# Two-part fp32r queries and keys on the two row halves of TensorE, and value products 512 wide

## The chip, the cores and the metric

The kernel runs on one core of one Trainium2 chip. The metric is the device time of one execution in microseconds, as the median over the runs shown. TensorE (PE) multiplies, VectorE (DVE), ScalarE (ACT) and GpSimd (POOL) do the elementwise work and the reductions, SyncE (SP) issues every DMA. PEld in the profile is TensorE's weight load.

## The reference

Input `x` is 16 batches of 256 channels by 512 positions. The conditioning branch is an attention with 16 heads of 16 channels; its output (16 x 256 x 512) goes through a ternary-quantized gated feed-forward with an RMS norm and is added to `x`.

```python
def proj(W):
    y = jnp.einsum('oc,bct->bto', W, x)
    return y.reshape(B, T, H, Dh).transpose(0, 2, 1, 3)
Q, K, V = (proj(Wq), proj(Wk), proj(Wv))
att = jnp.einsum('bhqd,bhkd->bhqk', Q, K) * (1.0 / math.sqrt(Dh))
att = att + b[0]
m = mask[:, None, None, :]
att = att * m + (1.0 - m) * NEG_INF
att = jax.nn.softmax(att, axis=-1)
y = jnp.einsum('bhqk,bhkd->bhqd', att, V)
...
gate, up = jnp.split(gu, 2, axis=-1)
h = jax.nn.silu(gate) * up
hn = rms_norm(h)
return jnp.einsum('bsh,dh->bsd', hn, wq_p)
```

Weights of the feed-forward are quantized in groups of 64 to -1, 0 or 1 times the group's mean magnitude.

## The kernel before, in words

There are two phases. `attention` works through the 16 batches and quantizes the feed-forward's weights on the side; `feed_forward` then works through pairs of batches. The change lies in `attention` alone.

**Operands.** The products of queries and keys need more precision than bf16. So each query and key is split in three bf16 parts (ScalarE makes the first at L437, GpSimd the other two at L352 to L356), stored to DRAM (`store_parts`, L232) and loaded again (`load_side`, L239) so that six of the nine part products stand under each other along the contraction: 6 x 16 = 96 rows, then three rows for the mask's bias and, for the scores, three for the negated row maximum. A maximum product contracts 99 rows, a score product 102. One tile of each parity, `gu_n` and `qk_odd`, holds all 16 heads. `gu_n` later holds weights.

**Steps and units.** A batch has four steps, one for each group of four heads, and a step has eight units. In a step s three things go on at once: the row maxima of group s (16 products `mx_ps`, two in a unit, L746, each reduced by VectorE at L563), the scores of group s-2 (two products a unit into `sc_ps`, L715, exponentials on ScalarE at L464), and the value products of group s-2 or s-3 (`values`, L759: four heads on the four column strips of 32, fp32, half of the 512 queries in each unit). The four-unit lag is `AV_LAG`.

**Order and waits.** Every engine's order is written out by hand. TensorE's unit (`step`, L684) is: maximum, two scores, maximum, value products. The maxima alternate between two banks: product i waits until the reduction of product i-2 has been signalled (`max_done`). The scores alternate between two pairs of banks, held by ScalarE (`exp_done`). Behind some units stands a turn (`turns_of`): a query or key projection (`qk`, units 3, 6, 10, 13 of the batch's 32), a value projection (`v`, 21 and 27), a transpose of the collected maxima (`max`, 0, 8, 16, 24), a transpose of the output (`y`, 20, 23, 25, 26). VectorE has side work in its own order: copies of keys, the quantizer's sums and comparisons, the output's division.

**Queues.** SyncE issues in its written order: stores of the parts, reloads of the four groups of the next batch, the split maxima of each step (`load_max`, L260), weights. Batches 1 to 14 run in a loop of two.

Of the kernel before, what the change touches and what calls it, by code (L numbers as in the profile page):

```python
# [18 lines left out]
F32 = mybir.dt.float32  # L19
# [47 lines left out]
def attention(nc, x, mask, wq, wk, wv, b, w_gate_up, w_proj, parts_d, bias_d, y_d, wgu_d, wp_d, gu_n, gu_in):  # L67
    with ExitStack() as ctx:
# [7 lines left out]
        w_nat = sb("w_nat", [P, 3, CT, C])  # L76
# [5 lines left out]
        bias_p = sb("bias_p", [NB, 3, T], BF16)  # L82
# [5 lines left out]
        rest = sb("rest", [P, T])  # L88
        parts = sb("parts", [P, 2, 3, T], BF16)

        qk = (gu_n, sb("qk_odd", [P, 2, NH, T], BF16))
        shift_row = sb("shift_row", [3, T], BF16)
        zero = sb("zero", [P, 1])
# [3 lines left out]
        max_r = sb("max_r", [GH * TT, 2, P])  # L97
        max_p = sb("max_p", [GH * TT, 3, P], BF16)
        probs = sb("probs", [P, TT, GH, T])
        av_s = sb("av_s", [P, NG, T])  # L100
# [102 lines left out]
        def _(sp):  # L203
# [17 lines left out]
            for par in range(2):  # L221
                for side, row in enumerate((ROW_BIAS, ROW_MAX)):
                    sp.dma_start(qk[par][row:row + 3, side, :, :],
                                 shift_row[:, :].unsqueeze(1).broadcast_to([3, NH, T])).then_inc(shift_in, 16)
# [3 lines left out]
            def store_parts(batch, par, i):  # L228

                tile = 4 * batch + i  # L230
                wait(sp, qk_split, tile + 1, sp_passed)
                sp.dma_start(parts_d[par, i // 2, :, P * (i % 2):P * (i % 2) + P, :].rearrange("s c t -> c s t"),  # L232
                             parts[:, i % 2, :, :]).then_inc(parts_out[i % 2], 16)

            def load_side(par, side, g):
                order = (Q_PART, K_PART)[side]
                heads = slice(GH * g, GH * g + GH)
                for n in range(NPROD):
                    sp.dma_start(qk[par][DH * n:DH * n + DH, side, heads, :],  # L239
                                 parts_d[par, side, order[n]].rearrange("(h d) t -> d h t", d=DH)[:, heads, :]).then_inc(qkx_in[par][g], 16)  # L240

            def load_bias(batch, par, g):
                sp.dma_start(qk[par][ROW_BIAS:ROW_BIAS + 3, 1, GH * g:GH * g + GH, :],
# [915 lines left out]
```

## Time and profile before

| | |
|---|---|
| median of 3 runs | 1817.53 us (1816.84 to 1819.52) |
| profiled execution | 1820.88 us |
| its span | 1819.1 us |
| TensorE busy | 1733.7 us (95%), 10572 instructions |
| VectorE busy | 1034.3 us (57%) |
| ScalarE busy | 988.7 us (54%) |
| GpSimd busy | 787.0 us (43%) |
| granted clock, mean | 0.976 |

The attention ends at about 1077 us of the span; what follows is the feed-forward. Shares are of the whole span. A matmul's shown duration holds its way through the array as well as its streaming, so the distance between the starts of two neighbours is what one of them costs. In the 40 slices of the page VectorE stands at 7 or 8 tenths through the attention and at 2 or 3 in the feed-forward:

```profile
PE   3799999999999999999999989999999999999997
DVE  2778878778787788788788833232323232323232
ACT  2376777677677577667677764333333333333332
```

### The profile page before, as it was taken

Reading aid. Unit: us, or ns where it says so; the run is one execution under the profiler, and the core shown is the slowest. Engines: PE = TensorE matmul, PEld = TensorE weight load, DVE = VectorE, ACT = ScalarE, POOL = GpSimd, SP = SyncE. Lnnn points to the kernel's source line nnn. Section 1 sums busy time; section 2 is a strip of 40 time slices with the busy share of each in tenths; the row PEclk is TensorE's granted clock in tenths of the full one; section 3 lists DMA queues with packets and bytes.
Section 4 is the critical chain, followed back from the end, with each engine's and each line's share of the span. In section 5 each row is a group of like instructions: output and inputs, shape, how many; then the busy total and the mean of one; then the engine's idle time right before and its main releaser. Section 6 shows DMA issues by size and latency. Waiting matters only on the chain. (4 is left out here: it accounts for less than half of the span.)

```text
span 1819.1 us, 33645 instructions
## 1 busy us (share of the span) xinstructions
PE 1733.7 (95%) x10572; PEld 1002.7 (55%) x10572; DVE 1034.3 (57%) x1712; ACT 988.7 (54%) x1453; POOL 787.0 (43%) x850
## 2 busy tenths in 40 slices
PE   3799999999999999999999989999999999999997
PEld 2333434334333343344344337888888888888886
DVE  2778878778787788788788833232323232323232
ACT  2376777677677577667677764333333333333332
POOL 4455655555555466455456312333323232324221
PEclk9799999999999999999999999999999999999998
DMA  4344334334434423433342431001101010101010
GB/s 128 114 124 128 96 121 136 94 111 130 118 99 126 133 87 123 127 112 104 118 127 88 137 102 53 24 30 41 46 24 46 23 46 23 46 23 46 0 47 23
DMA packets 147452, 151.16 MB, mean 83 GB/s; under 512 B 22700, under 2 KB 126828, under 8 KB 147340
## 3 DMA queue, kind: packets, MB, share of 16 engines
q1 hardware_dynamic: 147340, 149.52, 26.4%
q8 instruction: 89, 1.46, 0.3%
q14 instruction: 23, 0.19, 0.0%
HBM read 100.17 MB, written 48.28 MB: 82 GB/s over the span
## 5 line engine op out<-in xcount | busy, mean ns | idle before, releaser
L563 DVE TENSOR_REDUCE neg_max<-mx_ps 128x1 f32<-128x512 f32 x1024 | 679.8, 689 | 198.8 <-PE mx_ps L746 193.6
L464 ACT ACTIVATE probs<-sc_ps 128x1024 f32<-128x1024 f32 x512 | 520.0, 1021 | 236.0 <-PE sc_ps L715 235.0
L955 POOL TENSOR_TENSOR ssq<-ssq,sq 128x512 f32<-128x512 f32 x120 | 168.0, 1400 | 451.6 <-ACT sq L1003 451.6
L759 PE MATMUL av_ps<-probs,vx 128*32 128x256 f32 x4096 | 329.8, 395 | 0.0
L1031 DVE TENSOR_TENSOR h<-up_ps,silu 128x512 f32<-128x512 f32 x128 | 88.5, 692 | 412.6 <-PE up_ps L1100 341.3
L746 PE MATMUL mx_ps<-gu_n 99*128 99x512 bf16 x512 | 197.3, 392 | 26.4 <-DMA gu_n<-parts_d 16.2
L746 PE MATMUL mx_ps<-qk_odd 99*128 99x512 bf16 x512 | 198.5, 393 | 21.7 <-issue 17.1
L1001 ACT ACTIVATE hh<-h 128x512 fp32r<-128x512 f32 x128 | 80.9, 632 | 254.2 <-DVE h L1031 254.2
L1100 PE MATMUL gate_ps<-yh,wgu 128*128 128x512 f32 x512 | 199.3, 389 | 1.2 <-POOL power L944 1.2
L1088 PE MATMUL out_ps<-wp,hh 128*128 128x512 f32 x512 | 200.1, 391 | 0.4 <-DVE hl L1035 0.4
L1088 PE MATMUL out_ps<-wp,hl 128*128 128x512 f32 x512 | 199.3, 389 | 0.0
L1100 PE MATMUL gate_ps<-yl,wgu 128*128 128x512 f32 x512 | 199.2, 389 | 0.0
L1100 PE MATMUL up_ps<-yh,wgu 128*128 128x512 f32 x512 | 199.2, 389 | 0.0
L1100 PE MATMUL up_ps<-yl,wgu 128*128 128x512 f32 x512 | 199.2, 389 | 0.0
L759 PEld LDWEIGHTS av_ps<-probs,vx 128*32 128x32 f32 x4096 | 81.6, 108 | 197.9 <-issue 168.0
L995 ACT ACTIVATE silu<-gate_ps 128x512 f32<-128x512 f32 x128 | 76.7, 599 | 194.8 <-PE gate_ps L1100 194.8
L352 POOL TENSOR_TENSOR rest<-qk_f,parts 128x512 f32<-128x512 f32 x64 | 74.3, 1160 | 205.1 <-ACT parts L437 204.9
L715 PE MATMUL sc_ps<-gu_n 102*128 102x512 bf16 x512 | 158.5, 391 | 0.0
L715 PE MATMUL sc_ps<-qk_odd 102*128 102x512 bf16 x512 | 152.8, 380 | 0.2
L1035 DVE TENSOR_TENSOR hl<-h,hh 128x512 fp32r<-128x512 f32 x128 | 88.7, 693 | 88.0 <-ACT hh L1001 88.0
L746 PEld LDWEIGHTS mx_ps<-gu_n 99*128 99x128 bf16 x512 | 49.3, 97 | 138.2 <-DVE neg_max L563 82.2
L746 PEld LDWEIGHTS mx_ps<-qk_odd 99*128 99x128 bf16 x512 | 50.0, 98 | 131.5 <-DVE neg_max L563 71.1
(102 smaller groups left out, 2385.7 us busy)
## 6 DMA issues: line engine op xcount, KB each, us to landing
parts_d<-parts SPq DMA_DIRECT2D x64, 384.0 KB, 2.5
gu_n<-parts_d SPq DMA_DIRECT2D x384, 64.0 KB
qk_odd<-parts_d SPq DMA_DIRECT2D x384, 64.0 KB
xs<-in_x_dram SPq DMA_DIRECT2D x16, 512.0 KB, 3.5
wf<-in_L_ffn_w_gate_up_dram SPq DMA_DIRECT2D x32, 256.0 KB, 3.0
y_d<-y_s SPq DMA_DIRECT2D x16, 512.0 KB, 3.3
yf<-y_d SPq DMA_DIRECT2D x16, 512.0 KB, 4.3
gu_n<-in_x_dram SPq DMA_DIRECT2D x8, 1024.0 KB, 7.4
```

The source lines that it names most:

```text
L464: act.activation(probs[:, k, 2 * half:2 * half + 2, :], sc_ps[j % 2][:, :, :], ACT.Exp).then_inc(exp_done, 1)
L563: dve.tensor_reduce(out=neg_max[:, par, i:i + 1], in_=mx_ps[i % 2][:, :], axis=AX.X, op=ALU.max, negate=True).then_inc(max_done, 1)
L715: last = pe.matmul(sc_ps[j % 2][:, h, :], qk[gpar][0:ROWS, 1, head, P * k:P * k + P], qk[gpar][0:ROWS, 0, head, :], start=True, stop=True)
L746: pe.matmul(mx_ps[i % 2][:, :], qk[par][0:ROW_MAX, 0, GH * st + h, P * q:P * q + P], qk[par][0:ROW_MAX, 1, GH * st + h, :], start=True, st ...
L759: last = pe.matmul(av_ps[32 * h:32 * h + 32, cols], vx[:, par, k, GH * g + h, :], probs[:, k, h, cols], start=(a == 0), stop=(k == TT - 1) ...
L955: pool.tensor_tensor(ssq[:, par, :], ssq[:, par, :], sq[:, f % 2, :], ALU.add).then_inc(ssq_done, 1)
L995: act.activation(silu[:, f % 2, :], gate_ps[f % 2][:, :], ACT.Silu).then_inc(silu_done, 1)
L1001: act.activation(hh[:, f % 2, :], h[:, f % 2, :], ACT.Copy).then_inc(hh_done, 1)
L1031: dve.tensor_tensor(h[:, f % 2, :], up_ps[f % 2][:, :], silu[:, f % 2, :], ALU.mult).then_inc(h_done, 1)
L1035: dve.tensor_tensor(hl[:, f % 2, :], h[:, f % 2, :], hh[:, f % 2, :], ALU.subtract).then_inc(hl_done, 1)
L1088: last = pe.matmul(out_ps[i][:, :], part[:, f % 2, P * i:P * i + P], wp[:, f, :], start=(f == 0 and part is hh), stop=(f == FT - 1 and par ...
L1100: last = pe.matmul(bank[f % 2][:, :], wgu[:, k, col + P * f:col + P * f + P], part[:, par, k, :], start=(k == 0 and part is yh), stop=(k = ...
```

## The change

Queries and keys are now split in two parts of fp32r (rounded fp32), and three part products are used: 48 rows, two of bias, two of maximum. So a maximum product contracts 50 rows and a score product 52. Even heads lie on partitions 0 to 63, odd heads on 64 to 127, and each product uses a tile of 64 rows by 128 columns of the array, at its upper or lower half. Consecutive maxima alternate between the halves, and the two scores of a unit come in the order odd, even. The value products are 512 wide and stand in even units only. The bytes of a load stay about the same; a side of a group is loaded by four DMAs instead of six, a tile of parts is stored by two instead of one, and the maxima of a step are loaded by four instead of three. GpSimd's split of a tile is one operation instead of three, that of the maxima two instead of four.

```diff
-Q_PART = (0, 0, 0, 1, 1, 2)
-K_PART = (0, 1, 2, 0, 1, 0)
-NPROD = len(Q_PART)
+NPROD = 3
 ROW_BIAS = NPROD * DH
-ROW_MAX = ROW_BIAS + 3
-ROWS = ROW_MAX + 3
+ROW_MAX = ROW_BIAS + 2
+ROWS = ROW_MAX + 2
+HALF = 64
...
-        parts = sb("parts", [P, 2, 3, T], BF16)
+        parts = sb("parts", [P, 2, 2, T], F32R)
-        qk = (gu_n, sb("qk_odd", [P, 2, NH, T], BF16))
+        qk = (qk_even, sb("qk_odd", [P, 2, HP, T], F32R))
...
             def load_side(par, side, g):
-                order = (Q_PART, K_PART)[side]
-                heads = slice(GH * g, GH * g + GH)
-                for n in range(NPROD):
-                    sp.dma_start(qk[par][DH * n:DH * n + DH, side, heads, :],
-                                 parts_d[par, side, order[n]].rearrange("(h d) t -> d h t", d=DH)[:, heads, :]).then_inc(qkx_in[par][g], 16)
+                for odd in range(2):
+                    dst = qk[par][HALF * odd:HALF * odd + ROW_BIAS, side, GP * g:GP * g + GP, :].bitcast(F32)
+                    src = parts_d[par, side].rearrange("(h o) r t -> o r h t", o=2)[odd, :, GP * g:GP * g + GP, :]
+                    both, lead = ((0, 2 * DH) if side == 0 else (DH, 0))
+                    sp.dma_start(dst[both:both + 2 * DH], src).then_inc(qkx_in[par][g], 16)
+                    sp.dma_start(dst[lead:lead + DH], src[0:DH]).then_inc(qkx_in[par][g], 16)
...
-                pool.tensor_tensor(rest[:, :], qk_f[:, slot, :], parts[:, slot, 0, :], ALU.subtract).then_inc(split_step, 1)
-                wait(pool, split_step, 2 * tile + 1)
-                pool.tensor_tensor(parts[:, slot, 1, :], rest[:, :], zero[:, :].broadcast_to([P, T]), ALU.add).then_inc(split_step, 1)
-                wait(pool, split_step, 2 * tile + 2)
-                pool.tensor_tensor(parts[:, slot, 2, :], rest[:, :], parts[:, slot, 1, :], ALU.subtract).then_inc(qk_split, 1)
+                pool.tensor_tensor(parts[:, slot, 1, :], qk_f[:, slot, :], parts[:, slot, 0, :], ALU.subtract).then_inc(qk_split, 1)
...
                 def probs_times_v():
                     a = j - AV_LAG
                     lag = 3 if a < 0 else 2
-                    if av if a < 0 else exp:
-                        values(s - lag, (st - lag) % NG, par if st >= lag else 1 - par, a % UNITS,
+                    if a % 2 == 0 and (av if a < 0 else exp):
+                        values(s - lag, (st - lag) % NG, par if st >= lag else 1 - par, a % UNITS // 2,
                                batch if st >= lag else batch - 1)
...
-                        for h in range(2):
-                            head = GH * g + 2 * hh + h
-                            last = pe.matmul(sc_ps[j % 2][:, h, :], qk[gpar][0:ROWS, 1, head, P * k:P * k + P],
-                                             qk[gpar][0:ROWS, 0, head, :], start=True, stop=True)
+                        pair = GP * g + hh
+                        for odd in (1, 0):
+                            rows = slice(HALF * odd, HALF * odd + ROWS)
+                            last = pe.matmul(sc_ps[j % 2][:, odd, :], qk[gpar][rows, 1, pair, P * k:P * k + P],
+                                             qk[gpar][rows, 0, pair, :], start=True, stop=True)
...
-                h, q = i // TT, i % TT
+                odd, pair, q = i % 2, GP * st + i // (2 * TT), i // 2 % TT
+                rows = slice(HALF * odd, HALF * odd + ROW_MAX)
                 wait(pe, max_done, GH * TT * s + i - 1)
-                pe.matmul(mx_ps[i % 2][:, :], qk[par][0:ROW_MAX, 0, GH * st + h, P * q:P * q + P],
-                          qk[par][0:ROW_MAX, 1, GH * st + h, :], start=True, stop=True).then_inc(max_scored, 1)
+                pe.matmul(mx_ps[i % 2][:, :], qk[par][rows, 0, pair, P * q:P * q + P],
+                          qk[par][rows, 1, pair, :], start=True, stop=True).then_inc(max_scored, 1)
...
-                cols = slice(T // 2 * half, T // 2 * (half + 1))
                 for h in range(GH):
-                    last = pe.matmul(av_ps[32 * h:32 * h + 32, cols], vx[:, par, k, GH * g + h, :], probs[:, k, h, cols],
-                                     start=(a == 0), stop=(k == TT - 1), tile_position=(0, 32 * h),
+                    last = pe.matmul(av_ps[32 * h:32 * h + 32, :], vx[:, par, k, GH * g + h, :], probs[:, k, h, :],
+                                     start=(k == 0), stop=(k == TT - 1), tile_position=(0, 32 * h),
```

TensorE's order in two plain units of the loop, before (`L62` rows set registers for waits):

```order
L746 MATMUL mx_ps0<-qk_odd 128x512 [waits max_done]
L62 REGISTER_ALU
L715 MATMUL sc_ps1<-qk_odd 128x512 [waits exp_done]
L715 MATMUL sc_ps1<-qk_odd 128x512
L62 REGISTER_ALU
L746 MATMUL mx_ps1<-qk_odd 128x512 [waits max_done]
L759 MATMUL av_ps<-probs,vx 32x256 [waits exp_done]
L759 MATMUL av_ps<-probs,vx 32x256 x3
L62 REGISTER_ALU
L746 MATMUL mx_ps0<-qk_odd 128x512 [waits max_done]
```

And after, an even unit and the odd one behind it:

```order
L736 MATMUL mx_ps1<-qk_even_49 128x512 [waits max_done]
L63 REGISTER_ALU
L746 MATMUL av_ps<-probs,vx 32x512 [waits exp_done]
L746 MATMUL av_ps<-probs,vx 32x512 x3
L63 REGISTER_ALU
L736 MATMUL mx_ps0<-qk_even_49 128x512 [waits max_done]
L63 REGISTER_ALU
L705 MATMUL sc_ps1<-qk_odd 128x512 [waits exp_done]
L705 MATMUL sc_ps1<-qk_odd 128x512
L63 REGISTER_ALU
L736 MATMUL mx_ps1<-qk_even_49 128x512 [waits max_done]
```

The value products are twice as wide and stand between the second maximum of the even unit and the first of the odd one; between the odd unit and the next even one there are none.

## Rows read from the trace of the kernel before

**Rows 1.** Waits, 100 to 1040 us: who waited for whom, total, times, longest.
```profile
DVE neg_max L563 <- PE mx_ps L746: 163.9, 354, 3.7
...
PEld mx_ps L746 <- DVE neg_max L563: 129.7, 295, 1.3
```
**Rows 2.** Timeline of TensorE, a plain unit: start, duration, engine, line, tiles, count.
```profile
562.62 0.39 PE L746 MATMUL mx_ps<-gu_n 99*128 99x512 bf16 x1
562.85 0.60 PE L715 MATMUL sc_ps<-qk_odd 102*128 102x512 bf16 x2
563.28 0.38 PE L746 MATMUL mx_ps<-gu_n 99*128 99x512 bf16 x1
563.59 0.64 PE L759 MATMUL av_ps<-probs,vx 128*32 128x256 f32 x8
564.16 0.39 PE L746 MATMUL mx_ps<-gu_n 99*128 99x512 bf16 x1
```
**Rows 3.** Timeline of VectorE: the start's maxima, and plain units later.
```profile
57.59 3.68 DVE L563 TENSOR_REDUCE neg_max<-mx_ps 128x1 f32<-128x512 f32 x6 [2.04 <-PE mx_ps L746]
...
558.54 0.69 DVE L563 TENSOR_REDUCE neg_max<-mx_ps 128x1 f32<-128x512 f32 x1 [0.20 <-PE mx_ps L746]
...
563.05 1.34 DVE L563 TENSOR_REDUCE neg_max<-mx_ps 128x1 f32<-128x512 f32 x2 [0.20 <-PE mx_ps L746]
```
**Rows 4.** Timeline of TensorE in the step without scores.
```profile
58.34 0.39 PE L746 MATMUL mx_ps<-gu_n 99*128 99x512 bf16 x1 [0.57 <-DVE neg_max L563]
```
**Rows 5.** Timeline of TensorE, a projection's first fp32r products behind a wait.
```profile
26.62 0.51 PE L639 MATMUL misc<-xh,w_h 128*128 128x512 f32 x1 [0.79 <-DVE qk_f L552]
26.97 0.39 PE L639 MATMUL misc<-xl,w_h 128*128 128x512 f32 x1
```
**Rows 6.** Groups of instructions, 300 to 900 us, weight loads: busy us, mean ns | idle before.
```profile
L746 PEld LDWEIGHTS mx_ps<-gu_n 99*128 99x128 bf16 x316 | 30.5, 96 | 66.4 <-DVE neg_max L563 42.7 <-issue 5.5
...
L639 PEld LDWEIGHTS misc<-xh,w_h 128*128 128x128 f32 x78 | 14.6, 188 | 14.8 <-issue 11.9
```
**Rows 7.** Timeline of TensorE behind the last maxima, two value blocks in a row.
```profile
1057.49 1.07 PE L759 MATMUL av_ps<-probs,vx 128*32 128x256 f32 x16
1058.49 1.04 PE L715 MATMUL sc_ps<-qk_odd 102*128 102x512 bf16 x4
```
**Rows 8.** Timeline of TensorE: first row of three turns, and of what follows each.
```profile
565.70 0.50 PE L639 MATMUL misc<-xh,w_h 128*128 128x512 f32 x1
...
567.20 0.39 PE L746 MATMUL mx_ps<-gu_n 99*128 99x512 bf16 x1
...
592.88 0.66 PE L658 MATMUL misc<-ident,av_s 128*128 128x128 f32 x4
593.37 0.38 PE L746 MATMUL mx_ps<-gu_n 99*128 99x512 bf16 x1
...
594.90 0.39 PE L648 MATMUL misc<-w_h,xh 128*128 128x256 f32 x1
...
596.44 0.39 PE L746 MATMUL mx_ps<-gu_n 99*128 99x512 bf16 x1
```
**Rows 9.** Timeline of VectorE, the copy of a key tile.
```profile
576.02 0.68 DVE L552 SCALAR_TENSOR_TENSOR qk_f<-misc,mask_b 128x512 f32<-128x512 f32 x1
```
**Rows 10.** Line 456, one instruction a step: durations ns, first and last start.
```profile
L456 ACT ACTIVATE max_f<-misc x64: 250/250/268, 65.3 to 1054.9; 16x128 f32<-16x128 f32 x64
```
**Rows 11.** Timeline of TensorE, the first maxima.
```profile
49.46 1.01 PE L746 MATMUL mx_ps<-gu_n 99*128 99x512 bf16 x2 [16.21 <-DMA gu_n<-parts_d]
```
**Rows 12.** Timeline of SyncE's queue at the start, the loads of one side.
```profile
29.84 11.10 SPq L239 DMA_DIRECT2D gu_n<-parts_d  x24
```
**Rows 13.** Groups of instructions, 300 to 900 us: GpSimd's first operation on a tile.
```profile
L352 POOL TENSOR_TENSOR rest<-qk_f,parts 128x512 f32<-128x512 f32 x38 | 44.1, 1160 | 113.1 <-ACT parts L437 113.1
```
**Rows 14.** Windows: us, busy us of PE, PEld, DVE, ACT, POOL, granted clock, DMA.
```profile
65.00:70.00 5.00, 4.22 (x12) 2.28 (x10) 4.07 (x7) 1.31 (x3) 4.17 (x7) 0.74 0.23 77
...
85.00:90.00 5.00, 4.66 (x33) 1.72 (x33) 4.80 (x9) 4.87 (x6) 4.56 (x5) 1.00 0.29 86
```

More of the change, by code:

```diff
@@ L222, in _ @@
                 for side, row in enumerate((ROW_BIAS, ROW_MAX)):
-                    sp.dma_start(qk[par][row:row + 3, side, :, :],
-                                 shift_row[:, :].unsqueeze(1).broadcast_to([3, NH, T])).then_inc(shift_in, 16)
+                    for odd in range(2):
+                        sp.dma_start(qk[par][HALF * odd + row:HALF * odd + row + 2, side, :, :].bitcast(F32),
+                                     shift_row[:, :].unsqueeze(1).broadcast_to([2, HP, T])).then_inc(shift_in, 16)
             sp.wait_ge(x_split, CT)
@@ L258, in load_max @@
                 wait(sp, max_split, group + 1, sp_passed)
-                for i in range(3):
-                    sp.dma_start(qk[par][ROW_MAX + i:ROW_MAX + i + 1, 0, GH * g:GH * g + GH, :],
-                                 max_p[:, i, :]).then_inc(max_in, 16)
-            sp.wait_ge(bias_step, 5)
-            sp.dma_start(bias_d, bias_p[:, :, :]).then_inc(bias_stored, 16)
+                for odd in range(2):
+                    for i in range(2):
+                        row = HALF * odd + ROW_MAX + i
+                        sp.dma_start(qk[par][row:row + 1, 0, GP * g:GP * g + GP, :].bitcast(F32),
+                                     max_p[GP * TT * odd:GP * TT * odd + GP * TT, i, :].bitcast(F32)).then_inc(max_in, 16)
+            sp.wait_ge(bias_step, 3)
+            sp.dma_start(bias_d, bias_p[:, :, :].bitcast(F32)).then_inc(bias_stored, 16)
             sp.wait_ge(bias_stored, 16)
@@ L271, in _ @@
                 for i in range(2):
-                    sp.wait_ge(parts_out[i], 16 * side + 16)
+                    sp.wait_ge(parts_out[i], 32 * side + 32)
                 for g in range(NG):
@@ L295, in body @@
                     for i in range(2):
-                        wait(sp, parts_out[i], 32 * batch + 64, sp_passed)
+                        wait(sp, parts_out[i], 64 * batch + 128, sp_passed)
                     load_qkx(batch + 1, 1 - par, 0)
@@ L387, in _ @@
             split_x(0)
-            pool.wait_ge(fills, 2)
             for i in range(4):
@@ L434, in lead @@
                 wait(act, qk_copied, tile + 1)
-                wait(act, parts_out[i % 2], 32 * batch + 16 * (i // 2))
+                wait(act, parts_out[i % 2], 64 * batch + 32 * (i // 2))
                 act.activation(parts[:, i % 2, 0, :], qk_f[:, i % 2, :], ACT.Copy).then_inc(lead_done, 1)
@@ L462, in exps @@
                 if half == 0:
-                    wait(act, av_done, UNITS * (group - 1) + 2 * k + 2)
+                    wait(act, av_done, TT * (group - 1) + k + 1)
                 act.activation(probs[:, k, 2 * half:2 * half + 2, :], sc_ps[j % 2][:, :, :], ACT.Exp).then_inc(exp_done, 1)
             def copy_av(group, g):
-                wait(act, av_done, UNITS * group + UNITS)
+                wait(act, av_done, TT * group + TT)
                 wait(act, y_turned, TT * (group - g) // NG if isinstance(group, int) else group - g)
@@ L688, in step @@
                     if first and st == 0:
-                        pe.wait_ge(shift_in, 64)
-                    wait(pe, qkx_in[par][st], 16 * (2 * NPROD + 1) * (half + 1))
+                        pe.wait_ge(shift_in, 128)
+                    wait(pe, qkx_in[par][st], 16 * LOADS * (half + 1))
                 def probs_times_v():
@@ L775, in _ @@
                 step(NB, NB // 2, 0, st, {}, None, True, True, False)
-            for a in range(UNITS - AV_LAG, UNITS):
-                values(4 * NB - 1, NG - 1, 1, a, NB - 1)
+            for k in range((UNITS - AV_LAG) // 2, TT):
+                values(4 * NB - 1, NG - 1, 1, k, NB - 1)
             wait(pe, max_copied, 4 * NB)
```

72 lines of the change are left out of this document (32 added, 40 removed).

## The prediction

> **What bounds the kernel now.** I read the waits first. Over the long middle of the run VectorE waits for TensorE's row-maximum products and TensorE's weight loads wait for VectorE's reductions, in hundreds of small steps [rows 1]: the two engines run in lockstep through the two banks `mx_ps0` and `mx_ps1`, and neither is free of the other. The timeline of TensorE then gives one plain unit (two row-maximum products, two score products, one share of the value products) [rows 2]: maximum at 562.62, scores at 562.85, second maximum at 563.28, value products at 563.59, next unit at 564.16. So 0.23 + 0.43 + 0.31 + 0.57 = 1.54 us, with TensorE never idle. VectorE beside it is busy 1.34 us and idle 0.20 us [rows 3]. Fed without delay it reduces six banks in 3.68 us, 0.60 us each [rows 3], 1.20 us per unit. A plain unit is bound by TensorE, with 0.34 us to gain before VectorE bounds it. The question is whether the new order lets VectorE have that.
>
> Three lags come from the same views. From the issue of a maximum to the start of its reduction: 562.62 to 563.05, 0.43 us [rows 2, 3]. The reduction signals after 0.69 us [rows 3], though the next can start after 0.60. From that signal to the next issue on the same bank: a reduction starts at 57.59, so ends at 58.28, and the product that it releases is issued at 58.34 [rows 3, 4], 0.06 us.
>
> **The change part by part.** Take two units as a pair, A (even, value products at its end) and B (odd, none).
>
> Value products, 512 wide in A only. A block of eight in one unit takes 0.57 us to the next matmul, sixteen in a row take 1.00 us (1057.49 to 1058.49) [rows 2, 7], so eight more cost 0.43, and the rest, 0.14, is the change of array shape behind the block; the 0.31 ahead of it holds 0.22 of streaming and 0.09 of change. A block twice as wide streams as sixteen narrow ones: 1.00 + 0.09. TensorE saves 0.23 us per pair, but the block now stands in one piece in front of VectorE's next work. The Trainium skill says (TensorEngine Tiling (Array Packing), Key Properties) that a change of tiling mode drains the engine; these rows put 0.23 us on the two changes around a block.
>
> Maxima and scores, on row halves. In the new order neighbours alternate halves, so if two halves stream together the four products take two slots of 0.23 instead of four. But they are now fp32r, whose weights load in 188 ns against 96 for bf16 [rows 6]. Behind a wait this is seen: the first fp32r matmul takes 0.35 us to the next, 26.62 to 26.97, against 0.23 in the stream [rows 5, 2]. I add 0.11 us to each product that waits or follows a change of shape: lag to the reduction 0.54, issue to next issue 0.34. No row shows a half-height weight load; the bounds are 0 (as bf16 now) and 0.19 (all of the load).
>
> The plain pair, from the issue of A's second maximum as 0:
> - value block starts 0.34 + 0.09 = 0.43, ends 1.43; B's first maximum is issued there, its reduction starts 1.97, frees VectorE 2.57, signals 2.66;
> - A's second reduction runs 0.54 to 1.14. From then to 1.97 VectorE idles, 0.83 us;
> - B's second maximum (issued about 1.8) reduces 2.57 to 3.17, signals 3.26;
> - the next A's first maximum is issued 2.66 + 0.06 = 2.72, its second 3.26 + 0.06 = 3.32.
>
> Period 3.32 us, against 2 x 1.54 = 3.08: +0.24 us per pair. Two banks hold 1.2 us of VectorE's work and the block with its surroundings lasts 1.4, so TensorE's relief ends as its own waiting in B.
>
> Other work in a batch of 32 units. A projection of queries or keys costs 1.50 us between units (565.70 to 567.20), of values 1.54 (594.90 to 596.44), a turn of y 0.49 (592.88 to 593.37) [rows 8]. Behind an odd unit TensorE now has slack. With a query or key projection there (units 3 and 13), 2.00 + 0.09 + 1.50 = 3.59 replaces 2.72 as the next issue, and the next second maximum follows 0.34 later, at 3.93: +0.61 instead of +1.50. Saved 0.89, and as much for values (units 21, 27). Turns of y in units 23 and 25 vanish in slack, 0.49 each. Behind even units (6, 10, 20, 26) all is as before. Together 4 x 0.89 + 2 x 0.49 = 4.5 us saved.
> VectorE's side work has less slack where B is full: a key copy of 0.60 to 0.68 us [rows 9] between the two reductions of unit 11 costs 0.7, the same with the weight work at 13 and 14 costs 0.6, and y behind units 20 and 26 0.3 each, 1.9 together, against some 0.4 of such stalls now: +1.5.
> One batch: 16 x 0.24 - 4.5 + 1.5 = +0.8 us. The maxima's copies show 64 steps between 65.3 and 1054.9 us [rows 10], 15.7 us each, 62.8 a batch with the loop's jumps; some 15.5 batches have this shape: +13 us. Bounds of the pair give bounds of the sum: without the 0.11, 3.10 per pair; with 0.19, about 3.48.
>
> Start. TensorE waits 16.21 us for the first queries and keys [rows 11]. SyncE issues 24 loads of one side in 11.10 us, 0.46 each [rows 12]. A side now takes 16: -3.7; the first group 4 instead of 6: -0.9. GpSimd's split of a tile drops two of three operations of about 1.16 us [rows 13]: -2.3 once. Three more stores on the path at 0.46: +1.4. Sum -5.5. The two steps without scores run at VectorE's rate now, 0.60; with fp32r the loop over one bank is 0.54 + 0.69 + 0.06 = 1.29, 0.645 each: 32 x 0.05 = +1.6.
>
> At nothing: GpSimd's shorter splits later on (it is busy 43% of the span), SyncE's 40 loads a batch instead of 52 (18 us of 62), the fourth copy of the maxima (issued a whole step ahead of its use), the bytes, which stay about equal. The cover of both queues is a step's lead; were it gone, TensorE would stand at each step's first unit for what the load is late. Feed-forward is not touched. The last 16 units without maxima may return about 2 us, left out.
>
> Sum: +13 - 5.5 + 1.6 = +9 us on the profiled execution of 1820.9 (span 1819.1 and 1.8 around it), 1830. That execution lies 3.4 above the median 1817.5; the forecast against the median is 1827.
>
> The Trainium skill (TensorEngine Tiling (Array Packing), PSUM Bottleneck) warns that tiling speeds up TensorE and not the evacuation of PSUM; here that would mean 1.20 us per unit as the floor, and the pair cannot be under 2.40. The trace agrees that VectorE's 0.60 per bank is near.
>
> **The rivals.**
> 1. Weights of a half array load unseen, ahead of the wait or as fast as bf16's. For it: scores and maxima alternate halves, so a load need not disturb the other half. Against it: the load waits with its matmul in every row of a released product. The pair is 3.10, 16 x 15.5 x 0.22 = 55 us less: 1772. The Trainium skill (TensorE: Matmul & The Clock Gate, Weight-path perf modes) states that fast weight load is on for 128 columns of any type but FP32. By that rule fp32r would load as bf16 does, and this rival would be the forecast; the 188 ns of full-height fp32r loads here speak against it.
> 2. The halves don't stream together. Then B's second maximum is 0.1 late and A's second is issued at 2.72 + 0.34 + 0.47 = 3.53: +0.21 per pair, +52: 1879. For it: no row shows row halves; against it: eight value products of 256 columns, one after another at the maxima's rate, would need 8 x 0.11 = 0.88 us even in one pass, and stand in a block of 0.57 [rows 2], so column strips do stream together.
> 3. The clock. In the maxima-only stretch at 65 to 70 us TensorE's granted clock is 0.74 on average, part of it at 1.2 GHz: it fell after TensorE had issued one product per 0.60 us and rose behind projections; at 85 to 90, with full units, it was 2.4 GHz throughout [rows 14]. The new pair streams 4 slots of 0.22 plus 0.86 in 3.32 us, between the two. At 1.2 GHz TensorE's parts double and the pair takes about 5.2 us. If a quarter of the pairs run so: 4 x 1.9 x 15.5 = +118: 1945. It decides alone from about one pair in fifty: five slow pairs cost the forecast's whole sum of 9.
> 4. The relief lands: VectorE finds a product ready after the block, for instance because signals come earlier than I read. Pairs of 2.8 us: 16 x 15.5 x 0.52 = 129 less: 1698.
>
> **How the numbers follow.** Forecast 0.45 (its own range 1800 to 1855; of it 0.16 faster, 0.06 within 0.2%, 0.23 slower, since its sum is a difference of terms of 60 us), rival 1 0.14, rival 2 0.10, rival 3 0.23, rival 4 0.08. About 0.2% is what a measurement of this kernel can tell from no change. Faster 0.16 + 0.14 + 0.08 = 0.38, same 0.06, slower 0.23 + 0.10 + 0.23 = 0.56. The range takes in rival 1 and most of rival 3: 1768 to 1930.
>
> **What would show it.** Right: in plain stretches reductions in groups with one idle of about 0.8 us per pair behind the value block, pairs 3.3 us apart, TensorE's weight loads waiting for VectorE in every B, ScalarE's exponentials in uneven spacing; the first maximum at about 44 us. Wrong: pairs of 3.1 (weights), of 3.5 without overlapping halves (rival 2), rows of granted clock under 1 in the middle of batches (rival 3), VectorE idle under 0.3 per pair (rival 4), or a wait for DMA at a step's start.

## The result

The changed kernel takes 1828.39 us (median of 5 runs, 1825.99 to 1831.06) against 1818.14 (5 runs, 1816.84 to 1820.48) for the kernel before: ratio 1.0053, 95% interval 1.0039 to 1.0068. The forecast was 1827. Its profiled execution took 1825.99 us, its span 1824.2, which is 5.1 over the 1819.1 of before.

| | before | after |
|---|---|---|
| TensorE busy | 1733.7 us | 1666.2 us |
| TensorE matmuls | 10572 | 8524 |
| VectorE busy | 1034.3 us | 1007.9 us |
| GpSimd busy | 787.0 us | 605.1 us |
| first transpose of the maxima | 65.02 | 70.00 |
| first gate product (feed-forward) | 1102.20 | 1108.11 |
| queue of instructions, packets | 89 | 25 |

**The plain pair of units.** The page of after, engines and TensorE's row of the 40 slices; in the attention TensorE now drops to 8 in every third or fourth slice, where before it stood at 9 throughout:

```profile
PE 1666.2 (91%) x8524; PEld 1011.7 (55%) x8524; DVE 1007.9 (55%) x1709; ACT 995.9 (55%) x1453; POOL 605.1 (33%) x594
...
PE   4799899989989998999899879999999999999997
...
```

The waits of after, 100 to 1040 us (waiter, who is waited for: us in total, times, longest). They answer to [rows 1]; TensorE's loads wait 325.5 us for VectorE instead of 129.7, and VectorE's wait for TensorE has grown from 163.9 to 190.9 all the same:

```profile
PEld mx_ps L736 <- DVE neg_max L554: 325.5, 529, 1.2
...
DVE neg_max L554 <- PE mx_ps L736: 190.9, 217, 2.3
```

TensorE's timeline of after, the pair that answers to [rows 2]: start, duration, engine, line, tiles, count, idle time before:

```profile
558.34 0.50 PE L736 MATMUL mx_ps<-qk_odd 50*128 50x512 f32 x1
558.34 0.73 PE L705 MATMUL sc_ps<-qk_odd 52*128 52x512 f32 x2
558.68 0.39 PE L736 MATMUL mx_ps<-qk_odd 50*128 50x512 f32 x1
559.62 0.49 PE L736 MATMUL mx_ps<-qk_odd 50*128 50x512 f32 x1 [0.54 <-DVE neg_max L554]
559.71 0.64 PE L705 MATMUL sc_ps<-qk_odd 52*128 52x512 f32 x2
560.22 0.50 PE L736 MATMUL mx_ps<-qk_odd 50*128 50x512 f32 x1
560.65 1.07 PE L746 MATMUL av_ps<-probs,vx 128*32 128x512 f32 x8
561.64 0.49 PE L736 MATMUL mx_ps<-qk_odd 50*128 50x512 f32 x1
```

From 558.34 to 561.64 it is 3.30 us for two units (before 3.08). Maximum and first score start together at 558.34, where before neighbours start 0.23 us apart [rows 2]. (`qk_odd` is the tile of the odd batches; on which half a product lies is not in the row, only in the kernel's order.) The first maximum of the odd unit is issued straight behind the value block and the score pair stands beside it; then TensorE waits 0.54 us for a bank. VectorE's rows of the same place, four reductions and one idle of 0.73 us a pair:

```profile
558.88 2.57 DVE L554 TENSOR_REDUCE neg_max<-mx_ps 128x1 f32<-128x512 f32 x4 [0.37 <-PE mx_ps L736]
562.17 2.66 DVE L554 TENSOR_REDUCE neg_max<-mx_ps 128x1 f32<-128x512 f32 x4 [0.73 <-PE mx_ps L736]
```

**A batch.** The first transpose of each batch is followed by one copy on ScalarE, so every fourth of these copies marks a batch. Of before (start, duration):

```profile
510.14 0.25 ACT L456 ACTIVATE max_f<-misc 16x128 f32<-16x128 f32 x1
...
571.57 0.25 ACT L456 ACTIVATE max_f<-misc 16x128 f32<-16x128 f32 x1
...
638.56 0.25 ACT L456 ACTIVATE max_f<-misc 16x128 f32<-16x128 f32 x1
```

And of after:

```profile
517.69 0.25 ACT L451 ACTIVATE max_f<-misc 16x128 f32<-16x128 f32 x1
...
581.52 0.25 ACT L451 ACTIVATE max_f<-misc 16x128 f32<-16x128 f32 x1
...
643.98 0.25 ACT L451 ACTIVATE max_f<-misc 16x128 f32<-16x128 f32 x1
```

Here before takes 61.4 and 67.0 us, after 63.8 and 62.5. Over the loop, batches of before take 61.4 and 65.9 to 67.2 in turn, those of after 62.5 and 63.8. The long batch of before has this in TensorE's timeline, at the end of the loop over two batches:

```profile
614.28 0.64 PE L759 MATMUL av_ps<-probs,vx 128*32 128x256 f32 x8
617.63 0.60 PE L746 MATMUL mx_ps<-qk_odd 99*128 99x512 bf16 x1 [2.72 <-issue]
...
619.45 1.08 PE L759 MATMUL av_ps<-probs,vx 128*32 128x256 f32 x8
```

TensorE stands 2.72 us and nothing that the profile shows holds it ("issue"; the waits of [rows 1] have a row for these six, 17.1 us in all); then its products are longer, at a granted clock of 1.2 GHz: the unit from 617.63 to 620.46 takes 2.83 us instead of 1.54. The row of these waits, 100 to 1040 us, reads:

```profile
PE mx_ps L746 <- issue: 17.1, 6, 3.1
```

In the changed kernel the loop closes without either. Its row of TensorE at that place:

```profile
625.35 0.50 PE L736 MATMUL mx_ps<-qk_odd 50*128 50x512 f32 x1 [0.54 <-DVE neg_max L554]
```

The queue that brings instructions (packets, MB, share of the DMA engines), of after:

```profile
q8 instruction: 25, 0.41, 0.1%
```

And of before:

```profile
q8 instruction: 89, 1.46, 0.3%
```

89 packets are 1.46 MB, 16 KB each. Between 200 and 1000 us there are 62 before and 3 after. The reading is that before, the loop's instructions of TensorE are fetched anew at each return, and that the changed kernel, which has 757 in the loop instead of 885 (weight loads and the second pass of each fp32 value product not counted), keeps them; experiments 1 to 3 test it. The Trainium skill (Runtime: NRT & Kernel Launch, Instruction fetch mechanics) says that instructions come in blocks of 16 KiB, 256 of them, that TensorE's store holds 2048, and that a taken branch whose target isn't in the current window of two pages waits for a fetch. The 16 KB a packet agree. The window of two pages, 512 instructions, does not: the changed kernel's loop is longer and comes back without a gap, and here the measurement decides.

The 1.3 us between after's two batches go with one fall of the granted clock in every second, here behind a unit in which TensorE waits for VectorE twice (a key's copy lies between the reductions):

```profile
650.66 0.49 PE L736 MATMUL mx_ps<-qk_odd 50*128 50x512 f32 x1 [0.53 <-DVE neg_max L554]
...
652.08 1.15 PE L705 MATMUL sc_ps<-qk_even 52*128 52x512 f32 x2
```

**The sum by stages**, first transpose to first transpose: the first is 5.0 later; the first batch takes 68.7 instead of 61.5, +7.2; of the next 13 each has 1.1 more in its plain form (+14.3), seven have the clock's 1.3 (+9.1), and six of before had 4.5 to 5.8 at the loop's return (-30.7); the last +1.1. Together +6, and the first gate product is 5.9 later.

**The start.** Windows of 10 us (us, busy of PE, PEld, DVE, ACT, POOL, granted clock, DMA share, GB/s) of before:

```profile
80.00:90.00 10.00, 9.28 (x46) 3.26 (x46) 8.87 (x15) 7.71 (x10) 9.11 (x11) 0.83 0.22 68
90.00:100.00 10.00, 9.59 (x77) 3.75 (x79) 8.85 (x15) 5.88 (x8) 5.91 (x8) 1.00 0.45 125
```

The same windows of after:

```profile
80.00:90.00 10.00, 8.62 (x21) 4.56 (x20) 7.41 (x14) 2.02 (x3) 1.27 (x2) 0.50 0.23 60
90.00:100.00 10.00, 9.39 (x39) 4.82 (x37) 7.19 (x12) 6.46 (x9) 5.25 (x7) 0.54 0.51 146
```

After runs at 1.2 GHz where before has returned to 2.4. And its first maximum is not earlier, but at 51.21 instead of 49.46. SyncE's queue of after, the two stores of parts and the loads behind them:

```profile
22.61 3.41 SPq L232 DMA_DIRECT2D parts_d<-parts  x4
31.01 0.33 SPq L241 DMA_DIRECT2D qk_even<-parts_d  x1
...
38.40 3.28 SPq L232 DMA_DIRECT2D parts_d<-parts  x4
46.72 0.31 SPq L241 DMA_DIRECT2D qk_even<-parts_d  x1
```

### The profile page after: what moved, and what is told of

The parts are those of the page before. It is cut to its first block and busy times, and to the rows that moved or that the text cites. A ratio compares the mean times of both kernels' runs of the same rounds, so it can differ in the third digit from the quotient of the medians.

```text
span 1824.2 us, 28917 instructions
## 1 busy us (share of the span) xinstructions
PE 1666.2 (91%) x8524; PEld 1011.7 (55%) x8524; DVE 1007.9 (55%) x1709; ACT 995.9 (55%) x1453; POOL 605.1 (33%) x594
## 5 line engine op out<-in xcount | busy, mean ns | idle before, releaser
L554 DVE TENSOR_REDUCE neg_max<-mx_ps 128x1 f32<-128x512 f32 x1024 | 662.1, 685 | 231.1 <-PE mx_ps L736 229.5
L736 PE MATMUL mx_ps<-qk_even 50*128 50x512 f32 x512 | 226.7, 496 | 64.7 <-DVE neg_max L554 49.7
L746 PE MATMUL av_ps<-probs,vx 128*32 128x512 f32 x2048 | 275.4, 610 | 0.2
L736 PE MATMUL mx_ps<-qk_odd 50*128 50x512 f32 x512 | 221.2, 475 | 49.0 <-DVE neg_max L554 48.7
L736 PEld LDWEIGHTS mx_ps<-qk_even 50*128 50x128 f32 x512 | 89.3, 193 | 212.7 <-DVE neg_max L554 173.5
L358 POOL TENSOR_TENSOR parts<-qk_f,parts 128x512 fp32r<-128x512 f32 x64 | 81.9, 1279 | 362.9 <-ACT parts L432 362.9
L736 PEld LDWEIGHTS mx_ps<-qk_odd 50*128 50x128 f32 x512 | 86.9, 187 | 195.4 <-DVE neg_max L554 176.1
L705 PE MATMUL sc_ps<-qk_even 52*128 52x512 f32 x512 | 183.0, 459 | 0.0
L705 PE MATMUL sc_ps<-qk_odd 52*128 52x512 f32 x512 | 172.7, 447 | 1.1 <-ACT probs L459 1.0
L1087 PEld LDWEIGHTS gate_ps<-yh,wgu 128*128 128x128 f32 x512 | 96.1, 188 | 21.5 <-POOL power L931 1.5
```

Source lines behind the costliest of these rows:

```text
L358: pool.tensor_tensor(parts[:, slot, 1, :], qk_f[:, slot, :], parts[:, slot, 0, :], ALU.subtract).then_inc(qk_split, 1)
L554: dve.tensor_reduce(out=neg_max[:, par, c:c + 1], in_=mx_ps[i % 2][:, :], axis=AX.X, op=ALU.max, negate=True).then_inc(max_done, 1)
L705: last = pe.matmul(sc_ps[j % 2][:, odd, :], qk[gpar][rows, 1, pair, P * k:P * k + P], qk[gpar][rows, 0, pair, :], start=True, stop=True)
L736: pe.matmul(mx_ps[i % 2][:, :], qk[par][rows, 0, pair, P * q:P * q + P], qk[par][rows, 1, pair, :], start=True, stop=True).then_inc(max_sc ...
L746: last = pe.matmul(av_ps[32 * h:32 * h + 32, :], vx[:, par, k, GH * g + h, :], probs[:, k, h, :], start=(k == 0), stop=(k == TT - 1), tile ...
L1087: last = pe.matmul(bank[f % 2][:, :], wgu[:, k, col + P * f:col + P * f + P], part[:, par, k, :], start=(k == 0 and part is yh), stop=(k = ...
```

## The experiments

The forecast's mechanism is called theory A (the pair's lags, block and banks make the time). Theory B is that the lag of fp32r's weight loads does, theory C that the clock makes the slow start. The two traces gave the rest: theory I, that the loop's size in instructions makes the kernel before refetch, and its rival J, that it does not matter. All ratios are against the kernel before on the same chips, whose median lay between 1817.7 and 1819.1.

| run | us | packets | plain batch / with the loop's return |
|---|---|---|---|
| changed kernel | 1828.39 | 25 | 62.5 / 63.8 |
| row halves, values narrow | 1827.1 | 89 | 60.2 / 66 to 69 |
| wide values alone | 1784.7 | 25 | 61.3 / 61.3 |
| the same, products cut in two | 1816.49 | 89 | 61.4 to 62.2 / 65.2 to 67 |
| changed kernel, cut in two | 1870.65 | 89 | 62.5 to 64.8 / 67.5 to 71.7 |

**1. The two halves of the change, apart.** From the changed kernel, value products 256 wide in every unit; and from the kernel before, only the wide value products:

```diff
# row halves, values narrow
-                if a % 2 == 0 and (av if a < 0 else exp):
+                if av if a < 0 else exp:
...
# wide values alone, on the kernel before
-                cols = slice(T // 2 * half, T // 2 * (half + 1))
-                    last = pe.matmul(av_ps[32 * h:32 * h + 32, cols], ..., probs[:, k, h, cols],
+                    last = pe.matmul(av_ps[32 * h:32 * h + 32, :], ..., probs[:, k, h, :],
```

> Row halves and two-part fp32r kept; value products back to 256 wide in every unit. Theory A (what cancels the gain is the value block in one piece: 1.09 us ahead of VectorE's next product, with two banks holding 1.2): the unit is 0.34 + 0.34 + 0.09 + 0.57 = 1.34 us on TensorE and 1.29 on the loop over one bank, VectorE idle under 0.2 us a unit; a batch near 56 to 57 us against 62.6, so 1735 to 1755 us in all. Theory B (the lag of fp32r's weight loads cancels it): units stay above 1.5 us and the time above 1790. If the missing gap at the loop's jump is due to TensorE's fewer instructions, the gap of 2.7 us is back here, every second batch.

> The kernel before with nothing changed but the value products, 512 wide in even units. Theory A: the pair is 3.15 us against 3.08 (block ends 1.31 after the second maximum, its reduction 2.43, next first maximum 2.49, then two scores of 0.22 each on TensorE, 3.15), about +17 us for the pairs less some 5 to 10 from slack behind odd units: 1815 to 1835, and down to 1800 if the gap at the loop's jump goes. Rival (TensorE's 0.23 us saved per pair count in full): 57 us less, 1760.

Row halves alone: 1827.1 us (1824.88 to 1829.34), ratio 1.0048 [1.0030, 1.0066], not the 1735 to 1755 that theory A gave; its plain batches are 60.2 us and not 56 to 57, and its units of some 1.44 us are under the 1.5 of theory B, so neither text fits whole. Wide values alone: 1784.7 (1784.22 to 1786.96), ratio 0.9814 [0.9797, 0.9830], the fastest kernel here that keeps the computation, with the pair as expected and the time 15 us under the lowest expected. The first has the refetch, with the slow clock behind it for longer than in the kernel before (7 us on, at 631.83, a maximum still has 0.79):

```profile
616.85 0.49 PE L739 MATMUL mx_ps<-qk_even 50*128 50x512 f32 x1
...
619.72 0.50 PE L739 MATMUL mx_ps<-qk_even 50*128 50x512 f32 x1
...
624.81 0.79 PE L739 MATMUL mx_ps<-qk_odd 50*128 50x512 f32 x1 [3.43 <-issue]
...
631.83 0.79 PE L739 MATMUL mx_ps<-qk_odd 50*128 50x512 f32 x1
```

Between returns it is quicker than the kernel before: two units in 2.87 us (616.85 to 619.72), 60.2 us a batch against 61.4. The second has no gap, and its batches are 61.3 us, as the plain ones of before; its pair, wide in one unit, takes 3.15 us (632.56 to 635.71) against 3.08:

```profile
632.56 0.38 PE L743 MATMUL mx_ps<-qk_odd 99*128 99x512 bf16 x1
...
635.71 0.38 PE L743 MATMUL mx_ps<-qk_odd 99*128 99x512 bf16 x1
```

So the wide block itself gives TensorE nothing that the kernel can use; its gain of 33 us would lie in what it does to the loop. The row halves then cost 1828.4 - 1784.7 = 43.7 beside wide products, though beside narrow ones they cost 8 (1827.1 against 1819.0): on row halves the wide block makes a plain batch 2.3 us longer (62.5 against 60.2), on the full rows it doesn't (61.3 against 61.4).

**2. The loop's size by itself.** Each wide product is cut in two of 256 again, both in the same even unit: columns, order and waits stay, only the count goes back to 885. Once on the wide values alone, once on the changed kernel:

```diff
-                for h in range(GH):
-                    last = pe.matmul(av_ps[32 * h:32 * h + 32, :], vx[...], probs[:, k, h, :], start=(k == 0),
+                for cols in (slice(0, T // 2), slice(T // 2, T)):
+                    for h in range(GH):
+                        last = pe.matmul(av_ps[32 * h:32 * h + 32, cols], vx[...], probs[:, k, h, cols],
+                                         start=(k == 0 and cols.start == 0),
```

> The kernel with wide value products alone (1784.7), each wide product cut in two of 256 columns again, both halves one behind the other in the same even unit: the columns, the weights, the waits and the side of every unit stay, only the number of TensorE's instructions in the loop goes back from 757 to 885. Theory I (the loop over two batches no longer stays in the engine's instruction store above some size between 818 and 885): the instruction queue returns to some 89 packets, a gap of 2.7 us with nothing to wait for appears behind the loop's last unit and two units or more run at 1.2 GHz; 7 jumps of 3 to 5 us, 1784.7 + 20 to 35 = 1805 to 1820. Rival J (the gain of the wide products came from the columns lying in one unit, or from the fewer weight loads on the weight port, not from the loop's size): no gap, and 1785 to 1795, or slower evenly in every unit.

> The changed kernel with each wide value product cut in two of 256 columns again, both in the same even unit (885 instructions in the loop again). In the kernel before the same edit brought the refetch behind the loop's last unit back and cost 31.8 us (1784.7 to 1816.5). Theory I (the changed kernel's time holds a hidden gain of its own from the shorter loop): gap of 3 us and 89 packets back, 1828 + 18 to 35 = 1846 to 1863; the changed kernel already loses a clock fall of 1.7 us in every second batch, which the gap may bring instead of add, so nearer to 1850. Rival (its clock fall and the gap cost the same stretch, so nothing is added): 1828 to 1835.

On the wide values alone: 1816.49 us (1813.33 to 1817.74), ratio 0.9991 [0.9981, 1.0001]: +31.8 us, all of the gain. The gap of 2.5 to 3.2 us stands at each return, 89 packets are back, and a value block still takes the same 1.00 us to the next product. Its rows at the return and of its block:

```profile
610.78 1.07 PE L754 MATMUL av_ps<-probs,vx 128*32 128x256 f32 x16
611.78 0.39 PE L743 MATMUL mx_ps<-gu_n 99*128 99x512 bf16 x1
...
615.51 0.39 PE L743 MATMUL mx_ps<-qk_odd 99*128 99x512 bf16 x1 [2.69 <-issue]
```

Theory I holds and J falls. On the changed kernel: 1870.65 (1864.91 to 1874.01), ratio 1.0292 [1.0264, 1.0321], +42.3, more than the 18 to 35 expected. Its gaps are longer (2.9 to 3.9 us; here 3.57, with a product of 0.78 at 1.2 GHz behind it), and all but two of its batches without a return take 63.9 or 64.8 us, where the changed kernel has 62.5 and 63.8 in turn:

```profile
648.93 0.78 PE L736 MATMUL mx_ps<-qk_odd 50*128 50x512 f32 x1 [3.57 <-issue]
```

So the change is made of +53 us (1870.65 against 1817.7, or 2.9%) and -42 from the shorter loop.

**3. Where the loop falls out.** The value products wide in some head groups only (256 wide in every unit in the others): one group (855 instructions), two (823), three (793; the expectation says 789, four waits too few), on the kernel before; and one and two on the changed kernel.

```diff
+WIDE = (3,)          # (1, 3); (1, 2, 3)
...
+                if g in WIDE:
+                    if half:
+                        return
+                    cols = slice(0, T)
```

> The kernel before with the value products 512 wide in one head group of four alone, and 256 wide in the other three. The loop has 855 instructions of TensorE instead of 885, the units of three steps are as before. Theory I with the bound between 818 and 855: gap and 89 packets stay, 1811 to 1818. Theory I with the bound between 855 and 885: the gap goes, 1817.5 - 7 x 4 = about 1786, and then three of four steps show whether narrow products in every unit are slower or quicker than wide ones in every second. Rival J: a quarter of the gain of 33, so about 1809, with the gap.

> The kernel before with the value products 512 wide in head groups 1 and 3 and 256 wide in 0 and 2: 823 instructions in the loop, between 757 (no refetch) and 855 (refetch). If the bound is above 823 (the feed-forward's loop of 818 stays): 25 packets, no gap, about 1784, as with all four wide. If it is below: 89 packets, gap, 1811 to 1817.

> The kernel before with the value products 512 wide in head groups 1, 2 and 3 and 256 wide in group 0 alone: 789 instructions in the loop. The loop of 757 stays in the store and that of 823 does not (81 packets of instructions against 89 at 885, so it is over the bound by more than one packet). If the bound is above 789: 25 packets, no gap, 61.2 us a batch, 1784. If the loop is over it: the gap again, between 1806 and 1810; packets would fall to some 72.

> The changed kernel with the value products 512 wide in one head group of four and 256 wide in the other three (855 instructions in the loop). Its neighbours are the changed kernel (wide in all, 757, 1828.4) and the row halves with narrow products in all (885, 1827.1, with the gap at the jump). Theory I with the bound under 855: gap stays, 1822 to 1830. With the bound over 855: the narrow form's units of 59.1 us a batch without the jump, wide in a quarter, 59.8 a batch, so 2.4 a batch less than 1828 in 14 batches: about 1790 to 1797. Rival J: no gap matters, 1825 to 1830.

> The changed kernel with the value products 512 wide in head groups 1 and 3 and 256 wide in 0 and 2, 823 instructions in the loop. If the loop fits: between the narrow form without its gap (1827 - 30 = 1797) and the changed kernel (1828), about 1812. If not: 1840 to 1850, as wide in one group alone took 1842.

On the kernel before: one group 1815.98 us (ratio 0.9985 [0.9975, 0.9995]), two 1809.25 (0.9956 [0.9945, 0.9967]), three 1825.24 (1.0032 [1.0019, 1.0045]). All have the gap of some 3 us at each return. With three groups the queue of instructions moves 80 packets.

On the changed kernel one group takes 1842.19 (1.0125 [1.0108, 1.0142]) and two 1829.82 (1.0067 [1.0050, 1.0084]), with the gap in both. The bound for this loop lies between 757 and 793. Packets fall from 89 to 80 and then to 25 at once: a loop that is over the bound is not fetched in its surplus alone.

These counts leave out what TensorE also runs: a weight load for every product, and the second pass of each fp32 value product, which the trace shows as products and loads of their own. A turn of the loop has 904 products and 904 loads before, 712 and 712 with three groups wide, 648 and 648 in the changed kernel. With the other 237 instructions of the loop (241 with three groups) that is 2045, 1665 and 1533. The feed-forward's loop, with 818 instructions in the first way of counting, 776 of them products of one pass, comes to 1594, and it stays: no packet of instructions moves from 1360 to 1660 us, which is longer than a turn of it (some 176 us). In the first way 818 stays and 793 doesn't; in the second all agree, with the bound between 1594 and 1665. Nothing here shows why it lies there.

The gap came in every one of these runs, but what a mix is worth beside it did not come as expected: three groups wide took 1825 and not 1806 to 1810, and on row halves one group 1842 and not 1822 to 1830, two 1830 and not 1840 to 1850. Plain batches take 61.0 us with two groups wide and 61.9 with three, and 60.4 and 61.0 on row halves with one and two (where some have a fall of the clock besides). Why three are the slowest was not looked into.

**4. The weight loads.** The changed kernel with parts in bf16, so half the bytes and bf16's weight loads; its scores keep fewer bits.

```diff
-            parts = sb("parts", [P, 2, 2, T], F32R)
+            parts = sb("parts", [P, 2, 2, T], BF16)
-            qk = (qk_even, sb("qk_odd", [P, 2, HP, T], F32R))
+            qk = (qk_even, sb("qk_odd", [P, 2, HP, T], BF16))
```

> The changed kernel with two bf16 parts instead of two fp32r parts, so that queries and keys keep fewer bits than the task needs and a load moves half the bytes; order and shapes are unchanged. Theory B: without the 0.11 us of weight load seen behind each wait the pair is 3.10 instead of 3.30: 45 to 55 us less than the changed kernel, 1775 to 1785; the stretch at the start shrinks too. Rival (the load is not what the lag holds): within 5 us of 1828 apart from the first 120 us.

1776.25 us (1772.3 to 1778.7), ratio 0.9769 [0.9753, 0.9786]. The pair takes 3.08 us (558.61 to 561.69) in its timeline of TensorE:

```profile
558.61 0.39 PE L736 MATMUL mx_ps<-qk_even 50*128 50x512 bf16 x1 [0.56 <-DVE neg_max L554]
...
561.69 0.39 PE L736 MATMUL mx_ps<-qk_even 50*128 50x512 bf16 x1 [0.57 <-DVE neg_max L554]
```

Its weight loads take 94 ns on average (300 to 900 us; busy us, mean ns, idle before):

```profile
L736 PEld LDWEIGHTS mx_ps<-qk_odd 50*128 50x128 bf16 x320 | 24.4, 94 | 136.3 <-DVE neg_max L554 122.9 <-issue 8.7
```

In the changed kernel, same view, they take 187:

```profile
L736 PEld LDWEIGHTS mx_ps<-qk_odd 50*128 50x128 f32 x288 | 48.7, 187 | 107.0 <-DVE neg_max L554 97.6 <-issue 6.1
```

Type, bytes and with them the start (first maximum at 42.26) change together, so the 52 us are not the weight load's alone. Batches over the loop are 59.5 to 61.8 us instead of 62.5 and 63.8. By the copies of the maxima, 34 us go in the 14 batches from the second on, 2.4 each, where 3.30 - 3.08 = 0.22 a pair, 16 a batch, would be 3.5; 17 us are gone before the second batch.

**5. The order of the halves.**

```diff
-                        for odd in (1, 0):
+                        for odd in (0, 1):
```

> The changed kernel with the two scores of a unit in the order even, odd. The maximum of an even product is on the upper half and stands ahead of the scores, so now two neighbours are on one half twice in a pair (maximum even, score even; score odd, maximum odd) instead of never. Theory A (halves overlap, but the bank and its reduction bound the pair): each neighbour on the same half streams behind the other, 0.2 to 0.25 us later at most on the path of one maximum in two, so 0 to 3 us in all, 1825 to 1835, as the TensorE waits of 0.54 us have room. Rival (streaming of the halves is what carries the time): 0.2 us x 128 pairs x 2 = +50, about 1880.

1828.66 us (1824.61 to 1830.13), ratio 1.0048 [1.0032, 1.0065], the changed kernel's own time. Its pair is 3.31 us (558.42 to 561.73), with the same 0.73 of idle VectorE. A maximum and the score behind it are now written for one half, and yet their rows look as in the changed kernel:

```profile
557.14 0.50 PE L736 MATMUL mx_ps<-qk_odd 50*128 50x512 f32 x1
557.15 0.73 PE L705 MATMUL sc_ps<-qk_odd 52*128 52x512 f32 x2
557.48 0.40 PE L736 MATMUL mx_ps<-qk_odd 50*128 50x512 f32 x1
```

The delay of 0.2 to 0.25 us that the expectation gave to neighbours on one half is not there: the starts are 0.01 apart. So products of these shapes go two in a slot in either order, and starting together is no proof that it is the two halves that do it. Whether one half takes two products at once, or the score of the other half starts first, the rows don't tell.

**6. The clock at the start.** The changed kernel with three more products in each unit of the two steps without scores, into banks that the scores overwrite:

```diff
+                    if first and not exp:
+                        for odd in (0, 1, 0):
+                            pe.matmul(sc_ps[j % 2][:, odd, :], w_h[...], w_h[...], start=True, stop=True)
```

> The changed kernel with three products on constant weights added to each unit of the first batch's two steps without scores, into score banks that nobody reads. Theory C (the start lost 12 us mainly because TensorE stood at 1.2 GHz from about 71 to 98 us): the granted clock stays at 2.4 GHz there, the fourth transpose of maxima comes 7 to 11 us earlier than 122.45, and the whole is 1817 to 1821. Rival (the start lost its time to late loads): the fourth transpose stays within 2 us and the time at 1828.

1824.78 us (1819.92 to 1830.23, 10 runs), ratio 1.0035 [1.0022, 1.0048]: 3.6 less, a third to half of what was expected, and its interval overlaps that of the changed kernel; the trace is clearer than the time. The fourth transpose comes at 116.15 instead of 122.45, and the granted clock is 2.4 GHz where it was 1.2, then falls one window later:

```profile
80.00:90.00 10.00, 8.42 (x34) 3.91 (x32) 9.13 (x17) 5.09 (x8) 3.84 (x5) 0.99 0.33 102
90.00:100.00 10.00, 9.33 (x44) 4.81 (x44) 6.80 (x13) 5.36 (x8) 6.54 (x7) 0.67 0.52 151
```

At least 6.3 of the start's 12.2 us are the clock's. The last transpose is only 2 us earlier. The other 4 go in three batches from 764.10 us on: they take 64.8, 64.8 and 64.7 us at a mean clock of 0.95, where the changed kernel's take 63.9, 62.5 and 63.8 at 0.97, 1.00 and 0.97. Why the clock falls more often there is open.

## Why the forecast came near, step by step

- **The pair** held: 3.32 forecast, 3.30 measured, with the idle of VectorE 0.73 instead of 0.83, TensorE's wait behind the odd unit's first maximum, and two products in a slot (558.34 twice). Rival 2's pair of 3.53 falls; that it is the halves which stream together was assumed, and the order even, odd leaves it unproven.
- **The 0.11 us for a fp32r load** held in size: with bf16 the pair is 3.08, where the forecast had 3.10 without the 0.11 (type and bytes changed too). The rule from the Trainium skill that stood as rival 1 (TensorE: Matmul & The Clock Gate, Weight-path perf modes) did not give the time: half-height fp32r loads take 187 ns, twice the 94 of bf16. Whether fast loading is on for them no run tells.
- **One batch, +0.8**, was near for the form that it describes: 62.5 against 61.4 is +1.1. The step that failed is the base below it. It took 62.8 us as the batch "with the loop's jumps" and carried them over unread. They are 4.5 to 5.8 us in each second batch, and the change removes them, because 128 of the loop's instructions go. In the sum the term is -30.7; it was not there, though the waits that the prediction read first had its row.
- **The clock in the middle** was a rival and not a term. It falls for one stretch of some 4 us in two batches, 1.3 us each time: +9, far under the quarter of all pairs in rival 3, but as much as the whole forecast difference.
- **Start, -5.5**, had the wrong sign: +1.8. The loads of a side did fall by 3.7 (31.01 to 38.40 is 7.39 against 11.10 [rows 12]). But from the first store of parts to the loads behind it 8.40 us pass instead of 6.22 (23.62 to 29.84), and at the second 8.32 (38.40 to 46.72) instead of 3.83 (40.99 to 44.82): +6.7. Only the issue of more stores was counted, at 1.4. A stored tile has two parts of 4 bytes instead of three of 2, a third more, in four issues instead of two; with 2 bytes and the same four issues the second takes 5.08. So of the 8.32 some 3.2 go with the bytes, and the 5.08 are still 1.25 over before's 3.83, with fewer bytes in more issues. GpSimd's shorter split was priced at -2.3 and the first group's fewer loads at -0.9; the first store is issued 1.0 earlier (22.61 against 23.62), and the first maximum comes 4.49 behind its first load instead of 4.64.
- **First two steps, +1.6**, were priced at 2.4 GHz. Products at 1.2 GHz make a pair of maxima 1.58 us (52.75 to 54.33) where the forecast had 1.29, and the slow clock goes on, with a short return, to 99 us and comes back from 106 to 113: first transpose and first batch together are 12.2 late, less the 1.8 above +10.4 in place of 1.6. The filler took 6.3 away; that the rest is the clock's too is not shown.
- **Rival 4** (a pair of 2.8) fell with VectorE's idle of 0.73. Rival 3 is the clock above.
- **Nothing else moved**: no wait for a DMA at a step's start, and GpSimd's relief (787.0 to 605.1 us busy) gave nothing, as costed.

So 1827 against 1828.39 is luck for the most part, misses that cancel: -30.7 not seen, +9 for the clock, and some 16 more at the start. The forecast left the loop's gaps in place; the changed kernel with them takes 1870.65, 44 more than forecast. Rival 1's 1772 beside the 1776.25 of bf16 parts is chance too: it also left the gaps in, and of the 52 us gained with bf16 only 34 lie in the batches, where it had put 55.

## What to carry to other kernels

Count a loop's instructions on the engine that sets the pace, weight loads and second passes with them, before pricing an edit inside it: a gap put down to "issue" at the loop's first row, and a queue of instructions that moves some blocks each turn, is a cost that any edit may remove or bring. Change the count alone, with the columns left, to price it. And read the clock of the stretch that a term is for; here a price taken at 2.4 GHz was a fifth (1.29 for 1.58) to nearly a half (1.54 for 2.83) short at 1.2.

## What the runs showed of the hardware

- A loop of 1533 instructions on TensorE, weight loads and second passes counted (757 without them), runs without fetching; one of 1665 (793) fetches some 9 blocks of 16 KB at each return (55 packets between 200 and 1000 us, less the 3 of a loop that fits, over six returns). Loops over the bound stand 2.5 to 3.9 us at a return. In the kernel before TensorE goes on at 1.2 GHz for some 3 to 7 us, and a return costs 4.5 to 5.8 us. Bringing the fetch back cost 31.8 us on wide values alone and 42.3 on the changed kernel.
- The loop of the feed-forward, 1594 (818), never showed it; the queue moves 11 packets from 1120 to 1780 us in both kernels, none of them from 1360 to 1660.
- Products of 50 and 52 rows start two at a time (558.34), those of 99 and 102 rows one every 0.23 us; in which order the halves are written made no difference (1828.66 against 1828.39 us).
- Row halves with fp32r operands cost a weight load of 184 to 187 ns for 50 rows, the same as for 128 rows of that type (188) [rows 6].
- Narrow value products on row halves are the quickest plain batch of all with fp32r (60.2 us), but in a loop that doesn't fit. A kernel that has both wasn't found.
